# Mixing and routing in another order, first output half head split early, gated ranks per half

## What was changed

It touches every phase but the projection.

- Convolution: GpSimd starts its position angles and page indices only after VectorE has made `turns` for the long table.
- Mixing: the first two tiles of the tokens are loaded, then the weights, then the other tokens; after them five weights of the routing phase, which that phase loaded itself. The second tile's hidden product of the pair before is cut in two, with the low-rank products of the new pair between the halves.
- Routing: the rank product with `bmat` becomes one fp32r matmul over 96 rows (high x high, high x low, low x high stacked) in place of a float32 one over 32 rows; two more VectorE operations make the parts. The adapter mask goes to GpSimd, which also splits `bmat`. The filler matmuls stand behind the folded products, the x2 transposes behind the LoRA products, and VectorE makes its ranks in other groups.
- Attention: VectorE clears the pad columns of the scores in PSUM, where two matmuls did it; three filler matmuls stand for two. At the end GpSimd splits the first half of output head 0.
- Output: every head is split in two halves of 512 tokens, and TensorE waits for each half where it comes to it.
- Experts: ranks are signalled, gated and waited for in halves of 512.

```diff
@@ -395,6 +395,7 @@
             link(pool.tensor_tensor(dcoef[:, 0, :], cross[:, 1, 1, :], cross[:, 0, 0, :], ALU.subtract))
             link(pool.tensor_tensor(dcoef[:, 1, :], cross[:, 1, 0, :], cross[:, 0, 1, :], ALU.add))
             pool.tensor_tensor(norm[:, 2, :], norm[:, 0, :], norm[:, 1, :], ALU.add).then_inc(dcoef_ready, 1)
+            pool.wait_ge(y_turn, 1)
             rotary.indices(pool, const_in)
 
         @block.vector
...
-            sp.dma_start(xtok[:], dram["xtok"]).then_inc(x_in, 16)
+            sp.dma_start(xtok[:, 0:2], dram["xtok"][:, 0:2]).then_inc(x_in, 16)
             for dst, src in ((w1t, "w1t"), (a1h, "a1h"), (b1, "b1"), (lime, "lime")):
                 sp.dma_start(dst[:], dram[src]).then_inc(w1_in, 16)
+            sp.dma_start(xtok[:, 2:], dram["xtok"][:, 2:]).then_inc(x_in, 16)
+            for src in ("a2T", "w2t", "rw2", "lime_re", "bmat"):
+                sp.dma_start(k.ahead[src][:], dram[src]).then_inc(ahead_in, 16)
+            sp.wait_ge(ahead_in, 80)
 
         @block.gpsimd
         def _(pool):
...
-            def hidden(it, s, first):
+            def hidden(it, s, first, chunks=range(KC)):
 
                 if first:
                     pe.wait_ge(w1l_ready, KC)
-                pe.wait_ge(y1l_kept, it * 2 + s + 1)
-                for c in range(KC):
+                if 0 in chunks:
+                    pe.wait_ge(y1l_kept, it * 2 + s + 1)
+                for c in chunks:
                     for n, (y, w) in enumerate(((y1h, w1h), (y1h, w1l), (y1l, w1h))):
                         pe.matmul(ph[:, s, :], y[:, s, c, :], w[:, c, :], start=(c == 0 and n == 0),
                                   stop=(c == KC - 1 and n == 2))
+                if KC - 1 not in chunks:
+                    return
                 pe.wait_ge(z_kept, it * 2 + s + 1)
                 pe.matmul(ps[:, s, 192:192 + NH1], k.c("anchor"), zc[:, s, :], start=True, stop=True).then_inc(anchor_done, 1)
 
...
-                    hidden(it - 1, 1, False)
+                    hidden(it - 1, 1, False, range(KC // 2))
                 for s in S2:
                     pe.wait_ge(zmT_kept, it * 2 + s + 1)
                     pe.matmul(pb[:, s, :], zmT[:, s, :], lb0[:], start=False, stop=True).then_inc(base0_done, 1)
+                if not first:
+                    hidden(it - 1, 1, False, range(KC // 2, KC))
                 for s in S2:
                     mixed(it, s, first)
                     if not last:
...
@@ -833,16 +845,13 @@
     sb = lambda name, shape, dt=F32: k.sb(name, shape, dt, ctx)
     S2 = (0, 1)
     NRH = E2 + E2 * R2
-    lime = sb("lime_re", [P, R1, E1])
-    bmat = sb("bmat", [R1, D])
+    a2T, w2t, rw2, lime, bmat = (k.ahead[x] for x in ("a2T", "w2t", "rw2", "lime_re", "bmat"))
+    bparts = sb("bparts", [3 * R1, D], F32R)
     b2t = sb("b2t", [P, KC, AD2 * RC2])
-    a2T = sb("a2T", [P, KC, AD2 * RC2])
     low_base = sb("low_base", [AD2 * RC2, D])
     low_rank = sb("low_rank", [AD2 * RC2, NRH])
     ids_i = sb("ids_i", [P, TOK], I32)
...
-    zp = sb("zp", [P, TILES + 2, R1])
-    zs = sb("zs", [P, 2, R1])
-    zpT = sb("zpT", [R1, 2, P])
+    zp = sb("zp", [P, TILES, R1])
+    zp3 = sb("zp3", [P, TILES + 2, 3, R1], F32R)
+    zs = sb("zs", [P, 2, 3 * R1], F32R)
+    zpT = sb("zpT", [3 * R1, 2, P], F32R)
     x2 = sb("x2", [P, 2, D])
     x2b = sb("x2b", [P, 2, D])
     x2T = sb("x2T", [P, 2, KC, P])
...
-    lime_in, fold_in = k.sem("lime_in"), k.sem("fold_in")
+    bparts_ready = k.sem("bparts_ready")
     passed = k.sem("passed_route")
     load_first, split_first = first_weights(k, 0)
     with nc.Block() as block:
         @block.sync
         def _(sp):
-            for dst, src in ((lime, "lime_re"), (bmat, "bmat")):
-                sp.dma_start(dst[:], dram[src]).then_inc(lime_in, 16)
-            for dst, src in ((a2T, "a2T"), (w2t, "w2t"), (rw2, "rw2")):
-                sp.dma_start(dst[:], dram[src]).then_inc(fold_in, 16)
             for dst, src in ((b2t, "b2t"), (ids_i, "ids_b")):
                 sp.dma_start(dst[:], dram[src]).then_inc(r_in, 16)
             for dst, src in ((lb2, "lb2"), (bb2, "bb2")):
...
         def _(pool):
+            pool.tensor_copy(bparts[:], bmat[:]).then_inc(bparts_ready, 1)
+            pool.wait_ge(bparts_ready, 1)
+            pool.tensor_tensor(bparts[R1:2 * R1, :], bmat[R1:2 * R1, :], bparts[R1:2 * R1, :].bitcast(F32), ALU.subtract)\
+                .then_inc(bparts_ready, 1)
+            pool.wait_ge(r_in, 32)
+            pool.wait_ge(bparts_ready, 2)
+            pool.tensor_copy(amask[:], ids_i[:]).then_inc(amask_ready, 1)
+            pool.wait_ge(amask_ready, 1)
+            pool.tensor_scalar(amask[:], amask[:], k.c("adapter"), None, ALU.is_equal).then_inc(amask_ready, 1)
             pool.wait_ge(w2_in, 32)
 
...
-            keep_going(k, pe, pb[:, 1, :], 4)
-            pe.wait_ge(fold_in, 48)
             for c in range(KC):
                 pe.matmul(pb[:, 0, :], a2T[:, c, :], w2t[:, c, :], start=(c == 0), stop=(c == KC - 1))
             for c in range(KC):
                 fold = pe.matmul(pb[:, 1, 0:NRH], a2T[:, c, :], rw2[:, c, :], start=(c == 0), stop=(c == KC - 1))
             fold.then_inc(fold_done, 1)
-            pe.wait_ge(lime_in, 32)
+            keep_going(k, pe, ph[:, 0, :], 4)
 
             def ranks(it, s, first):
 
...
+                pe.transpose(pt[0:3 * R1, s, 0:P], zs[:, s, :].bitcast(F32), k.c("ident")).then_inc(zpT_done, 1)
 
             def delta(it, s):
 
                 pe.wait_ge(zpT_kept, it * 2 + s + 1)
-                pe.matmul(ph[:, s, :], zpT[:, s, :], bmat[:], start=True, stop=True).then_inc(delta_done, 1)
+                pe.matmul(ph[:, s, :], zpT[:, s, :], bparts[:], start=True, stop=True).then_inc(delta_done, 1)
 
             def turn_x2(it, s):
...
                     turn_hw(it, s)
+                if first:
+                    pe.wait_ge(w2_in, 32)
+                for s in S2:
+                    lora(it, s)
                 if not last:
                     for s in S2:
                         turn_x2(it + 1, s)
-                if first:
-                    pe.wait_ge(w2_in, 32)
-                for s in S2:
-                    lora(it, s)
-                if not last:
                     for s in S2:
                         adapt(it + 1, s)
                 for s in S2:
...
                          in1=k.z1[:].rearrange("p (t r) -> p t r", r=R1)[:, a:b], op0=ALU.mult, op1=ALU.mult))
-            link(dve.memset(zp[:, TILES:], 0.0))
+                link(dve.tensor_copy(zp3[:, a:b, 0:2, :], bc(zp[:, a:b], 2, 2)))
+                link(TT(zp3[:, a:b, 2, :], zp[:, a:b], zp3[:, a:b, 0, :].bitcast(F32), ALU.subtract))
+            link(dve.memset(zp3[:, TILES:].bitcast(F32), 0.0))
             ranks(0, 2)
             def fetch(t, s):
 
                 if not isinstance(t, int) or t >= 2:
                     dve.wait_ge(zpT_done, t - 1)
-                dve.tensor_copy(zs[:, s, :], zp[:].rearrange("p t r -> p (t r)")[:, bass.ds(t * R1, R1)]).then_inc(zs_ready, 1)
+                dve.tensor_copy(zs[:, s, :], zp3[:].rearrange("p t o r -> p (t o r)")[:, bass.ds(t * (3 * R1), 3 * R1)].bitcast(F32))\
+                    .then_inc(zs_ready, 1)
 
             def add_delta(it, s, first):
 
...
                 fetch(s, s)
-            dve.wait_ge(r_in, 32)
-            link(dve.tensor_copy(amask[:], ids_i[:]))
-            link(TS(amask[:], amask[:], k.c("adapter"), None, ALU.is_equal))
+            ranks(2, 4)
             for s in S2:
                 add_delta(0, s, True)
-            ranks(2, 4)
+            ranks(4, 6)
+            dve.wait_ge(amask_ready, 2)
             for s in S2:
                 pick_adapter(0, s)
             for s in S2:
...
                 gates(link, it)
                 assert link.n == PER, link.n
-                if first:
-                    ranks(4, TILES)
                 if not last:
                     for s in S2:
                         fetch(it * 2 + s + 4, s)
@@ -1222,6 +1234,8 @@
                         add_delta(it + 1, s, False)
                 for s in S2:
                     add_base(it, s, first)
+                if first:
+                    ranks(6, TILES)
                 if not last:
                     for s in S2:
                         pick_adapter(it + 1, s)
...
             peeled(pool, NB // 2, body)
+            first_o = k.qkT[:, 0:NB // 2, HH, :]
+            pool.wait_ge(o_kept, NB // 2)
+            pool.tensor_copy(k.oh0[:].rearrange("p (b n) -> p b n", n=NS), first_o).then_inc(first_high, 1)
+            pool.wait_ge(first_high, 1)
+            pool.tensor_tensor(k.ol0[:].rearrange("p (b n) -> p b n", n=NS), first_o,
+                               k.oh0[:].bitcast(F32).rearrange("p (b n) -> p b n", n=NS), ALU.subtract).then_inc(first_high, 1)
+            pool.wait_ge(first_high, 2)
             pool.wait_ge(wo_in, 16)
             for h in range(2):
```

(79 more changed lines are left out.)

## What the kernel has to compute

```python
# layer 0: a state-space convolution over the tokens gives y0 (kernel built from dt, A, C), then
#   y = W_up y0 + lora_B[e] (lora_A[e] y0), e = argmax of the gate; x1 = x + y
# layer 1: y1 = x1 mixed by the 32x32 matrix weights[condition] of its sequence
#   h = W y1 + b;  z = A y1;  weights pr of 8 experts from softmax, top 2 and a soft threshold
#   x2 = x1 + h + (0.5 * z * sum_e pr[e] LiMEs[e]) Bmat
# layer 2: adapter by sequence (A[id] B[id] x2), base and 8-expert LoRA of rank 16, top 2 -> x3
# layer 3: q, k, v of x3 with norm and rotary; paged attention over 512 cached + 32 new keys,
#   32 query heads on 8 key heads; y3 = Wo o
#   s = Wr y3 over 64 experts, top 16, softmax; out = x3 + 2 * sum_e g[e] B[e] (A[e] y3), rank 16
```

## Baseline

| | |
|---|---|
| median of 3 runs | 1521.4 us (1519.86 to 1525.24) |
| the profiled execution | 1526.68 us, span 1524.9 us, mean granted clock 0.979 |
| TensorE busy | 1434.1 us (94%) |
| TensorE weight loads | 1187.5 us (78%) |
| VectorE busy | 981.0 us (64%) |
| ScalarE busy | 641.3 us (42%) |
| GpSimd busy | 677.5 us (44%) |

### One profiled run, no edit

How to read it: one execution, slowest core, us unless ns; L and a number is a source line. 1 busy time by engine, 2 the same in 40 slices (tenths; PEclk the granted TensorE clock), 3 DMA queues, 4 the chain that set the end, 5 groups by cost and what they waited for, 6 DMA issues and landing times. The chain is left out here.

```text
span 1524.9 us, 30656 instructions
## 1 busy us (share of the span) xinstructions
PE 1434.1 (94%) x8091; PEld 1187.5 (78%) x8091; DVE 981.0 (64%) x2543; ACT 641.3 (42%) x1797; POOL 677.5 (44%) x796
## 2 busy tenths in 40 slices
PE   2889789999899999999899999999999999899998
PEld 2868456888688888888787888688888888787787
DVE  8634650877478887777543487577878777445443
ACT  1011122766455555555211566555555555312211
POOL 6042140666556666666400466666666666100300
PEclk9989888999899999999999999999999999999999
DMA  5710325111367777776213211177777777311101
GB/s 169 278 48 1 110 69 152 49 35 28 111 186 220 221 223 208 216 216 203 90 49 110 70 49 31 38 225 210 220 221 220 212 217 220 108 48 55 67 28 42
DMA packets 198011, 201.03 MB, mean 132 GB/s; under 512 B 26531, under 2 KB 158659, under 8 KB 196804
## 3 DMA queue, kind: packets, MB, share of 16 engines
q1 hardware_dynamic: 145476, 110.29, 23.9%
q0 software_dynamic: 25408, 77.75, 16.8%
q10 hardware_dynamic: 27072, 12.33, 2.8%
HBM read 189.70 MB, written 10.57 MB: 131 GB/s over the span
## 5 line engine op out<-in xcount | busy, mean ns | idle before, releaser
L1569 POOL DMA_INDIRECT vb<-in_vrows,vidx x256 | 247.7, 968 | 164.2 <-PE ops L1621 102.5
L1734 DVE CUSTOM_DVE_ANT_0 smin<-sps,mask 128x576 f32<-128x576 f32 x256 | 193.8, 757 | 123.4 <-PE sps L1593 120.0
L1621 PE MATMUL ops<-pT,vb 128*128 128x128 f32 x2048 | 270.9, 275 | 0.6 <-DMA vb<-in_vrows,vidx 0.6
L1667 ACT COPY pT<-tps 128x512 f32<-128x512 f32 x256 | 150.1, 586 | 283.3 <-PE tps L1603 282.3
L1454 POOL TENSOR_TENSOR qc<-qc,qs 128x256 f32<-128x256 f32 x160 | 158.5, 1010 | 229.5 <-DVE qs L1434 229.3
L1621 PEld LDWEIGHTS ops<-pT,vb 128*128 128x128 f32 x2048 | 249.4, 192 | 0.8 <-DMA vb<-in_vrows,vidx 0.8
L1690 ACT ACTIVATE pm<-smin,low 128x544 f32<-128x544 f32 x256 | 191.8, 749 | 13.0 <-DVE low L1734 11.2
L1591 PE MATMUL sps<-kq 128*128 128x288 f32 x512 | 168.8, 412 | 4.9 <-DMA kq<-in_kpages 3.2
L1316 PE MATMUL pq<-wh,x3h 128*128 128x512 f32 x384 | 159.3, 415 | 4.1 <-PEq L153 4.1
L1603 PE MATMUL tps<-cst,pm 128*128 128x128 f32 x1024 | 154.6, 274 | 2.0 <-DVE pm L1754 2.0
L1593 PE MATMUL sps<-kq 128*128 128x256 f32 x512 | 153.7, 382 | 0.0
(11 more groups left out here) (353 smaller groups left out, 2547.6 us busy)
## 6 DMA issues: line engine op xcount, KB each, us to landing
kq<-in_kpages SPq DMA_DIRECT2D x772, 64.0 KB
kq<-in_wqkv SPq DMA_DIRECT2D x48, 256.0 KB, 2.6
toep<-scratch_kpad SPq DMA_DIRECT2D x16, 512.0 KB, 4.9
kq<-in_kpages ACTq DMA_DIRECT2D x124, 64.0 KB
worw<-in_wo SPq DMA_DIRECT2D x28, 256.0 KB, 2.7
rtab<-scratch_ropetab SPq DMA_DIRECT2D x2, 2048.0 KB, 11.4
scratch_vnew<-qc SPq DMA_DIRECT2D x64, 64.0 KB, 1.8
vb<-in_vrows,vidx POOLq DMA_INDIRECT x256
```

The lines of the kernel that those rows point to most:

```text
L1569: pool.indirect_dma_start(vb[:, s, c, :], None, vrows, bass.IndirectOffsetOnAxis(vidx[:, s, c:c + 1], 0)).then_inc(v_in[s], 16)
L1621: last = pe.matmul(ops[:, s, h * P:(h + 1) * P], vb[:, s, c, h * HD:(h + 1) * HD], pT[:, us, c * P:(c + 1) * P], start=(h == 0 and c == 0) ...
L1667: act.copy(pT[:, us, :], tps[:, 0, :]).then_inc(pT_kept, 1)
L1734: dve.tensor_tensor_reduce(out=sm[:, us, :].rearrange("p (j n) -> p j n", j=2), in0=sps[:, us, :, 0:CA], in1=mask[:].rearrange("p (j n) -> ...
```

## Expected

The prediction took TensorE, busy 94% of the span, as the bound. Its terms, 6.5 + 4 + 1.5 + 1.5 + 1 + 1.5 + 0.5 = 16.5 us, less 2.5 us, gave 14 us: 1507.4 us, range 1501 to 1515.

## Measured

The edit saved 1.3% of the run time.

| | before | changed |
|---|---|---|
| median, 4 runs each | 1522.77 us | 1503.29 us |
| lowest to highest | 1519.86 to 1525.24 us | 1499.25 to 1504.45 us |
| ratio, 95% interval | | 0.9868, 0.9841 to 0.9895 |
| the profiled execution | 1526.68 us, span 1524.9 us | 1504.45 us, span 1502.4 us |
| mean granted clock | 0.979 | 0.984 |

The kernel is 1.3% faster, about 20 us. TensorE's busy time fell by 10.3 us, so of the 22.5 us between the two spans nearly half is not waiting but execution time.

What follows compares the result with a forecast made beforehand.

Steps and rivals of the forecast that it cites:

- Mixing gives 4 us by the loads and 1.5 us by moving half a hidden product: Mixing: weights landing some 6 us earlier nearly end a 4.3 us wait; half a hidden product covers most of 2.6 us.
- The early half of output head 0 gives 6.5 us: Output projection: GpSimd's split inside attention cuts two waits, 8.0 us together, to about 1.5 us for the phase entry.
- Routing gives 1.5 us: Routing: one fp32r pass over 96 rows halves the 7.9 us rank product; after offsetting costs, 1.5 us is counted.
- The feared new waits: Routing: TensorE meets its other waits sooner, which with other costs holds the phase's counted gain to 1.5 us.
- Moving GpSimd's angles later gives 1 us: Head of the kernel: a 0.69 us VectorE operation took 1.41 us beside GpSimd's angles; moving those later gains 1 us.
- Experts give 1.5 us: Experts: gating the ranks per half takes 1.5 us off a TensorE wait of 3.6 us.
- The score pad is worth 0.5 us: Attention: the changed handling of the score pad gains 0.5 us.
- Take off 2.5 us for new waits: Whole kernel: 2.5 us of the 16.5 us summed gain comes back as new waits.
- The feared other way: Attention ends: GpSimd's splits finish after TensorE; with routing's reordered VectorE chain costing several us, 16.5 us are lost: 1524 us.

## Afterwards

### Why the prediction was right, and where its steps were off

The main cause of the gain of about 20 us (1522.77 to 1503.29 us) is that TensorE idles less in mixing and before the output phases, and that its waits there had cost it its clock as well: in the traces that is 8.0 and 7.2 of 22.5 us. The largest piece is the order of the loads in mixing. With the 1 MB of weights and three smaller loads behind only a quarter of the tokens, the last of them lands 3.8 us sooner; the wait of 4.3 us falls to 0.5, and the matmuls behind it, which had run at 0.63 us each (1.2 GHz), run at 0.39 us (2.4 GHz), which is another 4.2 us. That is 8.0 us of mixing's 11.0. It was shown by this order alone in the kernel before (1518.32 against 1525.18 us, clock 1.00 instead of 0.69 from 90 to 100 us), by taking it back in the changed kernel (mixing 88.0 us, not 79.9), and by filling the wait with four idle matmuls while the data stayed late (84.0 us).

Only that first run resolves its piece in the time of the whole kernel: 5.9 us less, 3.4 to 8.5. Taken back one at a time in the changed kernel, the loads' order, the split of the hidden product, the output halves and the new routing moved the kernel by 2.1, -0.3, 3.8 and 0.2 us by the ratios, where the stretches in question moved by 8.1, 3.0, 7.6 and 3.3 us. The changed kernel itself has four runs, from 1499.25 to 1504.45 us, and all these intervals overlap with its own. So the shares below are those of single traces, and the whole times do not confirm them one by one.

- The forecast was 1507.4 us, range 1501 to 1515, faster with a chance of 0.93; the median came out 1503.29 us. It had the direction and the places right, and put the gain at 14 us where the median shows 19.5.
- "Mixing gives 4 us by the loads and 1.5 us by moving half a hidden product" was mis-sized, and this is the largest error. The 4 us of wait were right (3.8), though the loads came 3.8 us earlier and not "some 6", and ScalarE had waited for the last of four loads, 128 KB for the expert vectors, when the weights had already been there for 3.2 us. The second cost was missed: TensorE's matmuls ran at the low clock from the end of the wait at 85.7 us to about 97 us, another 4.2 us. The page before had a sign of it, a clock digit of 8 in the slice from 76 to 114 us. The split of the hidden product was worth 3.0 us, not 1.5: all kernels with it took 56.7 us for the stretch behind the first hidden product, all without it 59.7 to 59.8. Of that, 2.3 us are waits (three of 0.5 to 0.8 us for the tiles of x, and 0.2 us less before the last hidden product); in the other 0.7 us TensorE is busy, 53.3 us against 52.6 for 310 matmul records, and why was not found.
- "The early half of output head 0 gives 6.5 us" came near the measured 7.2 us by luck. The waits gave only 4.6 us of it: two of 4.0 us became two of 1.7, since 3.3 us stayed for the phase entry and not 1.5. The other 2.6 us are the clock's, which the forecast didn't name (first 10 us of each output phase at 1.00, not 0.83). With whole heads again the kernel took 1507.97 us, 3.8 us more by the ratios, and attention and output together took 844.6 us against 833.0 to 837.8 in all traces with the early half.
- "Routing gives 1.5 us" was low: 3.2 us. With the old routing phase in the changed kernel it took 75.8 us against 72.5. The rank product fell from 7.9 to 2.9 us, more than the half that was forecast. The feared new waits came (4.5 us for the masked product of the adapters, 0.8 before), but other waits of the phase fell as much, and its idle time is 16.0 us against 15.9. The low clock took back 3.2 us in the adapters' base product (10.7 us for 7.5) and, since the folded products and the fillers only changed places behind a wait, almost nothing there (3.1 us more in the one, 2.7 less in the other); the x2 transposes went from 7.2 to 4.5 us.
- "Moving GpSimd's angles later gives 1 us" failed: TensorE's first matmul starts at 26.06 us, 26.18 before. The one VectorE operation fell from 1.41 to 0.69 us as forecast and VectorE finished that table 1.4 us earlier, but the angles then ran beside its next steps, and a product of 64 columns went from 0.22 to 0.76 us and the next operation from 0.19 to 0.93:

```profile
18.71 0.76 DVE L405 TENSOR_TENSOR dcoef<-dcoef,norm 128x64 f32<-128x64 f32 x1
19.50 0.93 DVE L455 SCALAR_TENSOR_TENSOR sm<-htrig 128x32 f32<-128x32 f32 x1
```

```profile
18.35 2.04 POOL L203 TENSOR_TENSOR ang<-pos,cst 128x512 f32<-128x512 f32 x2
```

  The Trainium skill, "SBUF — State Buffer", section "SBUF: two separate sides", says that VectorE and GpSimd share one port pair, which a VectorE operation with two SBUF inputs or a GpSimd operation holds to itself until it has ended. The lines agree: VectorE's product of two SBUF tiles took 0.76 us, over three times as long, while GpSimd's two operations, 2.04 us together, ran. No run moved the angles elsewhere, so the port as the cause is not shown by an experiment.
- "Experts give 1.5 us" had the size right, 1.4 us, but not the way to it: the wait for the gated ranks fell by 3.1 us (0.5 instead of 3.6) and not by 1.5, new waits of 0.8 us came, and TensorE was busy for 0.7 us more (111.7 us, 111.0 before).
- "The score pad is worth 0.5 us" had the size right for the second attention phase: from the first filler to the first score matmul it took 2.65 us, 3.07 before, since a wait of 0.75 us went and a filler came. In the first one it took 4.35 us, 3.93 before, with the fillers at the low clock, so in the two profiled executions the term came to nothing.
- "Take off 2.5 us for new waits" was the wrong sign. New waits did come, in routing, but took the place of others there, and the clock, at nothing in the sum, gained 4.2 us in mixing and 2.6 us in output. That the second attention phase got 1.5 us longer doesn't speak for new waits by the change: TensorE waited 2.2 us there for gathered values, 0.6 before, and with the early half this phase took 326.5 to 329.2 us over the runs, without it 327.7 to 331.7.
- The feared other way, GpSimd's splits ending after TensorE, didn't come: in the changed kernel its last split starts at 705.58 us and takes 1.33 us, and TensorE's last product of that attention phase runs until 713.2 us.

### What to carry to other kernels

A wait of TensorE has two prices: its own length, and the matmuls behind it that run at 1.2 GHz. Read both, the wait and the granted clock of the 10 us behind it; here 3.8 us less of waiting gave 8.0, and twice 2.3 us less before the output phases gave 7.2. So put a load that the critical engine needs soon ahead of a larger one of which only the first part is needed, and where the data can't come sooner, fill the gap with idle matmuls: mixing got 4.0 us of 8.1 back, 3.3 of them by the clock. Look also at which load a wait really ends with: here ScalarE stood 3.2 us longer for a small load behind the weights, and the copy of its own that TensorE waited for needed neither. Whether that copy, put ahead, takes the wait away was not tried. Moving an operation on GpSimd out of the way of VectorE helped nothing here, where the place it went to was not free.

### What the runs showed of the hardware that was not expected

The price of a wait varies between executions of the same code. The same loads, issued in the same order, let ScalarE start on the weights at 79.50 us in one execution and at 81.04 us in another (the one with the whole hidden product, unchanged up to there). The wait was 0.5 us in the one and 2.0 us in the other, and in the second the clock fell to 0.50 from 86 to 90 us, so 1.5 us of later data came out as 4.6 us more from the start of mixing to the first hidden product (27.8 us for 23.1). The windows of that second run:

```profile
86.00:90.00 4.00, 4.00 (x16) 3.52 (x15) 2.17 (x9) 1.07 (x2) 3.61 (x3) 0.50 0.34 118
90.00:95.00 5.00, 5.00 (x27) 4.30 (x26) 0.45 (x3) 1.07 (x2) 1.78 (x2) 0.76 0.00 0
95.00:100.00 5.00, 5.00 (x27) 4.21 (x26) 2.10 (x10) 0.19 (x1) 2.00 (x3) 1.00 0.02 3
```

The clock's price doesn't follow the length of the wait. From the low-rank product to the first hidden product all executions do the same work, in 11.5 us at full clock. Behind a wait of 2.0 us it took 14.7 us, behind 4.3 us 15.7, and behind 6.9 us 14.8.

That may also be why single phases of single traces differ by 2 to 3 us (projection 0 took 163.1 to 165.8 us over the six traces of the changed kernel and its variants), and the four to five timed runs of most kernels here can't tell 3 us apart, though the stretches that run wholly at full clock agree to 0.1 us.
